# Attention with P normalised after its product with V, in whole-head instructions

**Trace summary.** How to read it: one execution, slowest core, us unless ns; L and a number is a source line. 1 busy time by engine, 2 the same in 40 slices (tenths; PEclk the granted TensorE clock), 3 DMA queues, 4 the chain that set the end, 5 groups by cost and what they waited for, 6 DMA issues and landing times.

```text
span 1609.7 us, 26555 instructions
## 1 busy us (share of the span) xinstructions
PE 1463.5 (91%) x8320; PEld 739.5 (46%) x8320; DVE 976.9 (61%) x2037; ACT 607.3 (38%) x1300; POOL 276.8 (17%) x230
## 2 busy tenths in 40 slices
PE   6899999999999999997799989899999989888678
PEld 3444444444444444544445445454554545444334
DVE  5778763333333334556777677676776776777663
ACT  4454441211221122224544554545445545445200
POOL 1122210000000000003222222222223222221230
PEclk9999999999999999999899999999999999989879
DMA  6100010000010010002444333333233332334002
GB/s 225 40 1 20 20 40 20 25 34 20 20 39 20 20 33 17 16 17 50 81 67 76 81 71 76 65 77 60 62 78 81 68 78 65 75 66 92 7 27 78
DMA packets 196603, 84.83 MB, mean 53 GB/s; under 512 B 186704, under 2 KB 186704, under 8 KB 196560
## 3 DMA queue, kind: packets, MB, share of 16 engines
q1 hardware_dynamic: 196560, 84.29, 22.2%
HBM read 34.97 MB, written 4.19 MB: 24 GB/s over the span
## 4 chain that ended last, share of the span: by engine, by line
PE 48%; DVE 23%; issue 11%; ACT 9%; POOL 6%; DVEq 1%; ACTq 1%; DMA 0%; SPq 0%; POOLq 0%
PE bank L327 16%; PE bank L329 16%; PE bank L328 15%; POOL r_cos L1328 5%; DVE bank L1089 4%; DVE p_hl L1105 4%; DVE r_sin L1080 3%; ACT p_e L770 3%; DVE r_sin L1079 3%; DVE r_cos L1078 3%; ACT p_hl L780 2%; ACT w_h L664 1%; PE bank L358 1%; DVE ao_l L1112 1%; DVE y_l L931 1%
## 5 line engine op out<-in xcount | busy, mean ns | idle before, releaser
L327 PE MATMUL bank<-yT_h,w_h 128*128 (+1 forms) x1040 | 399.4, 384 | 27.7 <-DVE w_l L1135 15.9
L328 PE MATMUL bank<-yT_l,w_h 128*128 (+1 forms) x1040 | 398.9, 384 | 0.0
L329 PE MATMUL bank<-yT_h,w_l 128*128 (+1 forms) x1040 | 398.3, 383 | 0.0
L1328 POOL TENSOR_TENSOR r_cos<-r_cos,r_sin 128x512 f32<-128x512 f32 x80 | 101.3, 1266 | 495.4 <-DVE r_sin L1080 495.4
L327 PEld LDWEIGHTS bank<-yT_h,w_h 128*128 (+1 forms) x1040 | 102.6, 99 | 153.1 <-issue 32.4
L1048 DVE SCALAR_TENSOR_TENSOR gated<-bank,silu_g 128x512 f32<-128x512 f32 x64 | 44.2, 691 | 209.0 <-PE bank L329 208.7
L770 ACT ACTIVATE p_e<-bank,sneg 128x512 f32<-128x512 f32 (+3 forms) x256 | 131.8, 523 | 89.0 <-DVE bank L1089 89.0
L329 PEld LDWEIGHTS bank<-yT_h,w_l 128*128 (+1 forms) x1040 | 102.8, 99 | 123.6 <-issue 5.4
L759 ACT ACTIVATE w_h<-r_cos 128x512 f16<-128x512 f32 (+1 forms) x80 | 50.4, 629 | 280.7 <-POOL r_cos L1328 280.7
L328 PEld LDWEIGHTS bank<-yT_l,w_h 128*128 (+1 forms) x1040 | 102.6, 99 | 112.3 <-issue 4.0
L737 ACT ACTIVATE silu_g<-bank 128x512 f32<-128x512 f32 x64 | 38.1, 595 | 295.3 <-PE bank L329 295.3
(11 more groups left out here) (122 smaller groups left out, 2614.0 us busy)
## 6 DMA issues: line engine op xcount, KB each, us to landing
stage<-w_in SPq DMA_DIRECT2D x21, 768.0 KB, 4.3
stage<-w_in SPq DMA_DIRECT2D x20, 640.0 KB, 4.2
pT<-p_hl SPq DMA_TRANSPOSE x256, 2.8
out<-x SPq DMA_DIRECT2D x4, 1024.0 KB, 4.3
x<-x_in SPq DMA_DIRECT2D x3, 1024.0 KB, 8.4
x<-x_in SPq DMA_DIRECT2D x4, 256.0 KB, 3.4
rope_c<-rope_in SPq DMA_DIRECT2D x1, 256.0 KB, 9.9
rope_s<-rope_in SPq DMA_DIRECT2D x1, 256.0 KB, 9.4
```

What stands on the lines that cost most here:

```text
L327: nc.tensor.matmul(dst, ah, bh, start=first, stop=False)
L328: nc.tensor.matmul(dst, ah, bl, start=False, stop=False)
L329: return nc.tensor.matmul(dst, al, bh, start=False, stop=last)
L1328: nc.gpsimd.tensor_tensor(r_cos[:, s], r_cos[:, s], r_sin[:, s], ALU.add).then_inc(rp_sum, 1)
```

**Timings so far.**

- time, median of 3 runs: 1611.26 us (1609.22 to 1611.35)
- the profiled execution: time, span: 1611.53 us, 1609.7 us
- TensorE matmul busy: 1463.5 us (91%)
- VectorE busy: 976.9 us (61%)
- ScalarE busy: 607.3 us (38%)
- GpSimd busy: 276.8 us (17%)
- mean granted TensorE clock: 0.966

**Task.**

```python
xq = apply_rotary_emb(xq)
xk = apply_rotary_emb(xk)
...
scores = jnp.einsum('bqhd,bkhd->bhqk', xq, xk) * scale
scores = scores + causal_add[None, None]
probs = jax.nn.softmax(scores, axis=-1)
attn = jnp.einsum('bhqk,bkhd->bqhd', probs, xv).reshape(B, S, q_size)
return attn @ Wo
```

**Change tried.** P is no longer divided by its row sum. The exponent's bias holds the logarithm of the scale, so that the exponentials are P times 256 times the unknown sum; one ScalarE cast gives the high part of a whole head, one GpSimd subtraction the low part, and one DMA transpose turns all ten blocks of both. In the product with V, P is now the stationary operand, block by block, so the output has queries on partitions, and VectorE multiplies by the reciprocal sums as it takes the output from PSUM. The output is then split (ScalarE, GpSimd) and transposed by a further DMA for each head. The maxima no longer scale the scores in place. `att_back` of the last step's first tile moves behind the product with V of head 0 and a query projection; some other calls of `att_step` change places. Declarations, semaphores and the order of calls on GpSimd are cut here.

```diff
 def ao_at(it, h):
-    return (h - 2) * L if h >= 2 else (2 + h) * L + (it % 2) * 2 * L
+    return (h - 2) * 2 * L if h >= 2 else (2 + h) * 2 * L + (it % 2) * 4 * L
...
             def flip_p(G):
                 need(eng, pv_ready, G - 1)
-                for qb in reversed(range(NT)):
-                    n = (qb + 1) * P
-                    eng.wait_ge(p_lo, 4 * G + NT - qb)
-                    at = (G % 2) * 2 * NP + 2 * Q_OFF[qb]
...
+                eng.wait_ge(p_lo, G + 1)
+                at = (G % 2) * 2 * NP
+                eng.dma_start_transpose(pT[:, at:at + 2 * NP].rearrange("p (j q) -> p j q", q=P),
+                                        p_hl[:, at:at + 2 * NP]).then_inc(pT_in[G % 2], 16)
+            def flip_ao(it, h):
+                need(eng, out_ready, X_ATT + NT * (it if h >= 2 else it - 1))
+                eng.wait_ge(ao_lo, GH * it + h + 1)
+                at, to = (h % 2) * 2 * L, ao_at(it, h)
+                eng.dma_start_transpose(aoT[:, to:to + 2 * L].rearrange("p (j q) -> p j q", q=P),
+                                        ao_hl[:, at:at + 2 * L]).then_inc(ao_in[h % 2], 16)
...
             def weigh_v(it, h):
-                pe.wait_ge(pT_in[h % 2], 128 * it + 64 * (h // 2) + 64)
-                need(pe, ao_lo, G)
-                for kb in range(NT):
-                    o = (h % 2) * 2 * NT * L + 2 * kb * L
-                    i = mm3(bank[5][:, kb * P:L], cols(v_h, v0 + kb * P, P), cols(v_l, v0 + kb * P, P),
-                            pT[:, o + kb * P:o + L], pT[:, o + L + kb * P:o + 2 * L], kb == 0, kb == NT - 1)
+                pe.wait_ge(pT_in[h % 2], 32 * it + 16 * (h // 2) + 16)
+                need(pe, ao_full, G)
+                for qb in reversed(range(NT)):
+                    for kb in range(qb + 1):
+                        o = (h % 2) * 2 * NP + 2 * Q_OFF[qb] + 2 * kb * P
+                        i = mm3(bank[5][:, qb * P:(qb + 1) * P], pT[:, o:o + P], pT[:, o + P:o + 2 * P],
+                                cols(v_h, v0 + kb * P, P), cols(v_l, v0 + kb * P, P), kb == 0, kb == qb)
...
                 scores(it, 2)
-                if prev:
-                    att_back(it - 1, 0)
                 pe.wait_ge(v_lo, it + 1)
                 weigh_v(it, 0)
...
                 if prev:
+                    att_back(it - 1, 0)
                     att_back(it - 1, 1)
                 scores(it, 3)
...
             def exps(G, h):                                      # ScalarE
+                act.wait_ge(s_neg, G + 1)
...
-                                             scale=-1.0, bias=sneg[:, o + qb:o + qb + 1],
+                                             scale=SCORE, bias=sneg[:, o + qb:o + qb + 1],
             def probs_hi(it, h):
-                act.wait_ge(s_inv, GH * it + h + 1)
...
-                for qb in reversed(range(NT)):
...
+                act.wait_ge(s_exp, 4 * (GH * it + h) + 4)
+                nc.scalar.activation(p_hl[:, 2 * e:2 * (e + NP)].rearrange("p (k s c) -> p k s c", s=2, c=P)[:, :, 0, :],
+                                     p_e[:, e:e + NP].rearrange("p (k c) -> p k c", c=P), ACT.Copy).then_inc(p_hi, 1)
             def ao_part(it, h):
-                nc.scalar.activation(cols(ao_h, ao_at(it, h), L), bank[5][:, :], ACT.Copy, scale=S_A / (S_P * S_Q)).then_inc(ao_hi, 1)
+                nc.scalar.activation(ao_hl[:, (h % 2) * 2 * L:(h % 2) * 2 * L + L], ao_n[:, (h % 2) * L:(h % 2 + 1) * L],
+                                     ACT.Copy).then_inc(ao_hi, 1)
...
                     for qb, at in parts:                         # VectorE, maxima
-                        s = bank[bk][:, at:at + (qb + 1) * P]
-                        nc.vector.tensor_scalar(s, s, -SCORE, None, ALU.mult, ALU.min, accum_out=sneg[:, o + qb:o + qb + 1]).then_inc(s_neg, 1)
+                        nc.vector.reduce_max(smax[:, o + qb:o + qb + 1], bank[bk][:, at:at + (qb + 1) * P], AX.X).then_inc(s_max, 1)
+                dve.wait_ge(s_max, 4 * G + 4)
+                nc.vector.tensor_scalar(sneg[:, o:o + NT], smax[:, o:o + NT], -SCORE, LOG_S_P, ALU.mult, ALU.add).then_inc(s_neg, 1)
...
-            def probs_lo(G, h):                                  # VectorE
-                for qb in reversed(range(NT)):
...
+            def ao_part(it, h):                                  # VectorE
+                nc.vector.tensor_tensor(ao_n[:, (h % 2) * L:(h % 2 + 1) * L].rearrange("p (t c) -> p t c", t=NT),
+                                        bank[5][:, :].rearrange("p (t c) -> p t c", t=NT),
+                                        sinv[:, h * NT:(h + 1) * NT][:, :, None].to_broadcast([P, NT, P]), ALU.mult).then_inc(ao_full, 1)
...
+            def probs_lo(G, h):                                  # GpSimd
+                pool.wait_ge(p_hi, G + 1)
+                nc.gpsimd.tensor_tensor(pair[:, :, 1, :], p_e[:, e:e + NP].rearrange("p (k c) -> p k c", c=P),
+                                        pair[:, :, 0, :], ALU.subtract).then_inc(p_lo, 1)
+            def ao_part(it, h):                                  # GpSimd
+                nc.gpsimd.tensor_tensor(ao_hl[:, o + L:o + 2 * L], ao_n[:, (h % 2) * L:(h % 2 + 1) * L], ao_hl[:, o:o + L],
+                                        ALU.subtract).then_inc(ao_lo, 1)
```

More of the change, by code:

```diff
@@ L167, in build @@
             p_hl = tmp("p_hl", 4 * NP, f16)
-            pT = tmp("pT", 2 * 2 * NT * L, f16)
-            ao_h, ao_l = tmp("ao_h", (GH + 2) * L, f16), tmp("ao_l", (GH + 2) * L, f16)
-            sneg, ssum, sinv = tmp("sneg", 8), tmp("ssum", 8), tmp("sinv", 8)
+            pT = tmp("pT", 4 * NP, f16)
+            ao_n, ao_hl = tmp("ao_n", 2 * L), tmp("ao_hl", 4 * L, f16)
+            aoT = tmp("aoT", (GH + 2) * 2 * L, f16)
+            smax, sneg, ssum, sinv = tmp("smax", 8), tmp("sneg", 8), tmp("ssum", 8), tmp("sinv", GH * NT)
         stage_ctx = ExitStack()
@@ L217, in build @@
         v_ready, v_hi, v_lo = sem("v_ready"), sem("v_hi"), sem("v_lo")
-        s_ready, s_neg, s_exp, s_scaled, s_inv = (sem(n) for n in ("s_ready", "s_neg", "s_exp", "s_scaled", "s_inv"))
+        s_ready, s_max, s_neg, s_exp, s_inv = (sem(n) for n in ("s_ready", "s_max", "s_neg", "s_exp", "s_inv"))
         p_hi, p_lo = sem("p_hi"), sem("p_lo")
@@ L221, in build @@
         y_flipped = sem("y_flipped")
-        pv_ready, ao_hi, ao_lo = sem("pv_ready"), sem("ao_hi"), sem("ao_lo")
+        pv_ready, ao_full, ao_hi, ao_lo = sem("pv_ready"), sem("ao_full"), sem("ao_hi"), sem("ao_lo")
+        ao_in = [sem("ao_in0"), sem("ao_in1")]
         lg_ready, xa_ready, gT_ready = sem("lg_ready"), sem("xa_ready"), sem("gT_ready")
@@ L305, in _ @@
                     later_chunk(it + FIRST_ATT_CHUNK + 5, CH_ATT)
+                if it:
+                    flip_ao(it - 1, 2)
                 if ln:
@@ L308, in _ @@
                 flip_p(GH * it + 1)
+                if it:
+                    flip_ao(it - 1, 3)
                 if ln:
@@ L311, in _ @@
                 flip_p(GH * it + 2)
+                flip_ao(it, 0)
                 flip_p(GH * it + 3)
+                flip_ao(it, 1)
+            flip_ao(NKV * B - 1, 2)
+            flip_ao(NKV * B - 1, 3)
             eng.wait_ge(x_new, X_MIX)
@@ L480, in att_back @@
                 if t == 0:
-                    pe.wait_ge(ao_lo, GH * (it + 1))
+                    pe.wait_ge(ao_in[0], 32 * (it + 1))
+                    pe.wait_ge(ao_in[1], 32 * (it + 1))
                 pe.wait_ge(x_new, X_ATT + NT * it + t - 1)
-                back(ATT_BANKS[t], t, ao_h, ao_l, slot(it // B + NQ + 1) + W_AO, (0, 1, 2, 3), True, True,
+                back(ATT_BANKS[t], t, aoT[:, :], aoT[:, L:], slot(it // B + NQ + 1) + W_AO, (0, 1, 2, 3), True, True,
                      lambda c: ao_at(it, c)).then_inc(out_ready, 1)
@@ L567, in att_end @@
                 weigh_v(last, 2)
+                weigh_v(last, 3)
                 mix_begin()
                 pe.wait_ge(x_new, X_MIX - NT)
-                transpose_ln(ln, (0,))
-                weigh_v(last, 3)
-                transpose_ln(ln, (1,))
+                transpose_ln(ln)
                 yT_there(ln)
@@ L763, in exps @@
                 o = (h % 2) * NT
-                n_done = 0
+                act.wait_ge(s_neg, G + 1)
+                need(act, p_lo, G - 1)
+                need(act, s_inv, G - 1)
                 for bk, parts in S_TILES:
-                    n_done += len(parts)
                     for qb, at in parts:
                         n = (qb + 1) * P
-                        act.wait_ge(s_neg, 4 * G + n_done)
                         nc.scalar.activation(p_e[:, e + Q_OFF[qb]:e + Q_OFF[qb] + n], bank[bk][:, at:at + n], ACT.Exp,
-                                             scale=-1.0, bias=sneg[:, o + qb:o + qb + 1],
+                                             scale=SCORE, bias=sneg[:, o + qb:o + qb + 1],
@@ L772, in exps @@
                                              accum_out=ssum[:, o + qb:o + qb + 1]).then_inc(s_exp, 1)
```

(132 more changed lines are left out.)

**After the run.** Change in run time: -2.5%.

The kernel after takes 1570.13 us (median of 4 runs, 1567.36 to 1571.3) against 1610.62 us before (4 runs): a ratio of 0.9747, 95% interval 0.973 to 0.9764, 40.5 us less. The profiled execution spans 1569.3 us.

What follows compares the result with a forecast made beforehand. The prediction took TensorE as the bound in steady attention steps, though not all of it: 3.83 of 47.20 us idle. It expected 2.1 us back a step, times 16 steps, 34 us, so 1577 us, range 1552 to 1614.

Steps and rivals of the forecast that it cites:

- 2.1 us were to come back in each step: TensorE in a steady attention step: 2.1 of its 3.83 us idle expected back, times 16 steps, 34 us.
- the case against itself: GpSimd's in-order queue, probabilities ahead of outputs and rotations, delays scores and back projection 2 us more each step: 1643 us; slower 0.21.
- 8.8 us leave VectorE: Four subtractions of a head, 4 x 0.550 = 2.2 us, leave VectorE: 8.8 of its 34.51 us in a step.
- VectorE's name on 53.5 us of 64.8: TensorE's idle from 800 to 1440 us: 39.5 us for the output's low half, 14.0 us for V's, both from VectorE.
- some 28 us of 47, which fits: GpSimd's load in a step: 16.2 us of added subtractions on top of 12.12, claimed to fit.
- The growth of the chain to the back projection: From the product with V to the back projection: about 1.2 + 2.8 = 4.0 us longer.
- The later place of the back projection: First tile's projection moves behind 24 of a step's 290 matmuls, about 3.6 us, roughly cancelling the chain's 4.0 us growth.
- some of the wait was to stay: TensorE's 39.5 us of waits for the attention output's low half, 800 to 1440 us: some would stay.
- TensorE's columns stayed the same: TensorE's product with V: the diff leaves its columns alone, still 3,840 streamed for a head.
- TensorE's 10.2 us behind the exponentials: TensorE's waits for exponentials that free the score banks, 10.9 us from 800 to 1440 us, claimed to stay.
- the stretch of 47.20 us that was called one step: Steady attention stretch taken as one step: 47.20 us holding 43.37 us of matmul, so 3.83 us idle.

**Why the prediction came out right, and which step failed.**

**The time.** 1577 us (1552 to 1614) was forecast, 1570.13 us measured. 2.1 us were to come back in each step, and a steady step went from 46.07 to 44.04 us, 2.0 us less. But the reason given for it was wrong, and that the sum met the time was luck: 40.5 us are what is left of a larger gain, which the sum did not contain, and of a cost of 29 us, which it named only in the case against itself.

**The main cause is the order of instructions on ScalarE, not the work that left VectorE.** Before, in two heads of a step, ScalarE cast the rotated query ahead of the attention output; that cast waited for GpSimd, the output's cast stood behind it, and VectorE stood idle for the output's cast, 54.9 us from 800 to 1400 us. Everything that VectorE had to do next, V's low half and the output for TensorE, came that much later. Moving only that cast back in two heads of a step of the kernel before took 1609.68 us to 1548.85 us, and putting the rotation ahead again in the kernel after, on ScalarE and GpSimd, took 1570.13 us to 1621.0 us. In the kernel before, ScalarE's order alone is enough for the gain; in the kernel after, the gain does not outlive the loss of the order, though how much of that loss comes from ScalarE and how much from GpSimd is not shown. The Trainium skill says that the queues of these engines keep their order, in "PSUM — Partial Sum Buffer", section "Engine vs sequencer instructions": "ScalarE/VectorE/GpSimdE queues are strict FIFO." This case's traces agree: an output's cast of 0.58 us, ready to go, was held up by another cast that waited 2.19 us.

**The step that failed: "8.8 us leave VectorE".** The prediction read the waits of TensorE, found VectorE's name on 53.5 us of 64.8, and took VectorE's load for the reason: the subtractions that the change takes off VectorE, 8.8 us of its 34.51 us in a step, were to give TensorE the 2.1 us back. The new order of ScalarE's casts was no term of the sum. But an engine that is named as the last releaser may itself have been waiting. With its subtractions cut to one column each in the kernel before, VectorE's busy time fell by 72 us and the kernel only by 11.5 us. With P's subtraction put back on VectorE in the kernel after, the time did not rise but fell, to 1541.01 us. VectorE's own waits, one view further, showed it: 54.9 us behind ScalarE's cast, and that cast behind GpSimd.

**The step that was mis-sized: GpSimd's work, "some 28 us of 47, which fits".** By busy time it did: 362 of 600 us. What costs is the place in its queue. P's subtraction takes 2.62 us there (2.9 us were estimated; VectorE does it in 1.48 us), the output's subtraction stands behind it, and P's late transpose holds up the output's in the DMA queue. The growth of the chain to the back projection, GpSimd's subtraction of the output and its transpose, was put at 1.2 + 2.8 = 4.0 us; in the traced head 8.8 us pass from ScalarE's cast of the output to the projection, 4.0 us of them in queues behind P. Putting P's subtraction back on VectorE gave 29 us and cut TensorE's wait for the transposed output from 29.5 to 13.8 us between 800 and 1400 us. The prediction's case against itself, GpSimd's in-order queue with the probabilities ahead of the outputs, had put this at 2 us a step; 29 us over 16 steps are 1.8 us, so it came true beside the gain and not in its place. Whether the output could have been put ahead of P on GpSimd and in the DMA queue was not tried.

**The steps that held.** The later place of the back projection was to cancel the longer chain, and some of the wait was to stay: from 800 to 1400 us 35.9 us became 29.5 us. That is a match of numbers only, since it is not the same wait: the old one goes with ScalarE's order alone (1.4 us are left), and the new one is that of the longer chain. The place was needed: with the old place in the kernel after (and a reciprocal moved with it) the time was 1650.91 us. By itself it was no gain: in the kernel before, with VectorE's residual update moved along, it cost 15.7 us. TensorE's columns stayed the same.

**A small miss.** TensorE's 10.2 us behind the exponentials (800 to 1400 us) were to stay, since these now wait for all four maxima; 0.6 us are left. ScalarE's order did not do that, as with it alone this wait was 28.1 us; which other part did was not tried apart. And the stretch of 47.20 us that was called one step held a little more than one; a step was 46.07 us.

**The account.** ScalarE's order alone is worth 60.8 us in the kernel before. The change as a whole is worth 40.5 us. What else it does therefore costs about 20 us net (if the parts add up), and P's subtraction on GpSimd alone costs 29 us. With that subtraction on VectorE the kernel after is 7.8 us faster than the kernel before with ScalarE's order alone (1541.01 against 1548.85 us): that much is left for all other parts of the change together.

**What to carry to other kernels.**

When a wait ends on an engine, ask what that engine was waiting for, and follow it until an instruction turns up that had its inputs and only stood in the wrong place; moving that one is cheaper than moving work. On an engine that serves several chains, issue what is ready first and what waits for another engine last. Free busy time on an engine does not make it a good home for a short piece of a long chain: count what it will stand behind, in that queue and in the next.

**What the runs showed of the hardware.**

**A long wait of TensorE cost more than itself.** With the old place of the back projection in the kernel after, the wait for the transposed output was 6.2 us in a step, 4.2 us more than the 2.0 us of a steady step of the kernel after; but a step took 49.4 us, 5.4 us more than the 44.0 us there. The windows of 3 us around one such wait show the granted clock (PEclk, the third column from the end):
```profile
1142.00:1145.00 3.00, 1.65 (x16) 1.02 (x13) 2.94 (x5) 0.00 (x0) 3.00 (x3) 1.00 0.25 49
1145.00:1148.00 3.00, 0.00 (x0) 0.00 (x0) 0.81 (x4) 2.62 (x9) 2.20 (x3) 0.68 1.06 203
1148.00:1151.00 3.00, 1.06 (x3) 0.50 (x4) 0.18 (x1) 1.83 (x3) 2.10 (x2) 0.50 0.28 54
1151.00:1154.00 3.00, 3.00 (x11) 1.12 (x10) 0.00 (x0) 0.00 (x0) 2.13 (x2) 0.69 0.00 0
1154.00:1157.00 3.00, 3.00 (x38) 2.29 (x37) 1.38 (x2) 0.34 (x1) 0.00 (x0) 1.00 0.00 0
```
TensorE stood still from 1143.7 to about 1149.9 us, and the clock went to 0.50, the level of 1.2 GHz, and stayed there into the matmuls that followed. The first seven start 0.42 us apart and the later ones of their size 0.22, which costs 1.4 us; behind every second of these waits it is twelve matmuls and 2.5 us. The kernel after has the same in some of its steps: behind a wait of 2.0 us each, one step (from 1139.94 us) saw a mean granted clock of 0.96 and took 44.92 us, the next (from 1184.86 us) stayed at 1.00 and took 43.32 us. That makes some 2.0 us a step with the old place and, with five such steps in eleven, some 0.7 us in the kernel after (an estimate from these steps), about the 1.2 us that the longer wait leaves open. From 800 to 1400 us the mean granted clock was 0.93 in that run, 0.94 with the old order in the kernel after, 0.98 in the kernel after and 0.99 with P's subtraction back on VectorE.

**VectorE slowed GpSimd.** With P's subtraction on VectorE, GpSimd's subtraction of 512 columns, 1.16 us in the kernel after, took up to 2.2 us when the two met:
```profile
1183.22 1.46 DVE L1111 TENSOR_TENSOR p_hl<-p_e,p_hl 128x1280 f16<-128x1280 f32 x1
1183.50 2.20 POOL L1341 TENSOR_TENSOR w_l<-r_cos,w_h 128x512 f32 x1 [3.16 <-ACT w_h L773]
```
GpSimd's ends 1.02 us after VectorE's. The Trainium skill, "SBUF — State Buffer", section "SBUF: two separate sides", calls the port pair that the two share an exclusive lock, held by whichever starts first for the whole instruction, when VectorE has two SBUF inputs and GpSimd reads SBUF, as here; the trace agrees, as the 1.02 us are nearly one whole subtraction of 1.16 us. The 29 us were gained in spite of it.
